# Eight buffers of gathered rows in place of four in the experts of layers 1 and 2, and a later turn of layer 2's second list

## What was changed

`xg`, the ring of gathered rows, grows from four buffers to eight in both layers (`AHEAD`); the rings of weights and of results stay at four. GpSimd issues eight gathers ahead of the loop, and in the loop the gather for n + 8 beside the scatter of n. The loops of layer 1 are unrolled by eight in place of four. In layer 2 the second list is exponentiated and turned after the first group's last expert (n = 31), nothing of the second group is turned or multiplied before, and its first eight gathers are issued in two fours, ahead of the scatters of experts 30 and 31.

```diff
-        self.pool_dmas = [Signal(ctx.enter_context(nc.semaphore(f"pool_dma{n}")), 0) for n in range(6)]
+        self.pool_dmas = [Signal(ctx.enter_context(nc.semaphore(f"pool_dma{n}")), 0) for n in range(10)]
...
             def gather(n):
-                if n >= RING:
-                    pool.wait_ge(y_kept.sem, y_kept.past(n - RING))
-                pool.indirect_dma_start(xg[:, n % RING, :], None, table,
-                                        bass.IndirectOffsetOnAxis(ap=from_i[:, n:n + 1], axis=0)).then_inc(xg_loaded[n % RING].sem, 16)
-
-            for n in range(RING):
+                if n >= AHEAD:
+                    pool.wait_ge(y_kept.sem, y_kept.past(n - AHEAD))
+                pool.indirect_dma_start(xg[:, n % AHEAD, :], None, table,
+                                        bass.IndirectOffsetOnAxis(ap=from_i[:, n:n + 1], axis=0)).then_inc(xg_loaded[n % AHEAD].sem, 16)
+
+            for n in range(AHEAD):
                 gather(n)
             for n in range(PAIRS):
                 pool.wait_ge(y_kept.sem, y_kept.past(n))
-                if n + RING < PAIRS and n > 0:
-                    gather(n + RING)
+                if n + AHEAD < PAIRS and n > 0:
+                    gather(n + AHEAD)
                 if n > 1:
                     pool.wait_ge(added[n % 2].sem, 16 * (n // 2))
                 pool.indirect_dma_start(sums, bass.IndirectOffsetOnAxis(ap=to_i[:, n:n + 1], axis=0),
                                         yo[:, n % RING, :], None, compute_op=ALU.add).then_inc(added[n % 2].sem, 16)
                 if n == 0:
-                    gather(RING)
-            for q in range(RING):
-                pool.wait_ge(xg_loaded[q].sem, 16 * (PAIRS // RING))
+                    gather(AHEAD)
...
                 dve.wait_ge(y_done.sem, y_done.past(n))
-                if q < 2 and ring is not None:
-                    dve.wait_ge(added[q].sem, ring * 32 - 16)
-                elif ring is not None:
-                    dve.wait_ge(added[q % 2].sem, ring * 32)
+                if ring is not None:
+                    dve.wait_ge(added[q % 2].sem, ring * (8 * AHEAD) + 16 * ((q - RING) // 2 + 1))
+                elif q >= RING:
+                    dve.wait_ge(added[q % 2].sem, 16 * ((q - RING) // 2 + 1))
...
+    AHEAD = 8
...
     SECOND = 28
+    LATE = LANES - 2
...
             def gather(n):
                 if n in (0, LANES):
                     pool.wait_ge(index_ready.sem, index_ready.past(n // LANES))
-                if n >= RING:
-                    pool.wait_ge(xt_done.sem, xt_done.past(n - RING))
-                pool.indirect_dma_start(xg[:, n % RING, :], None, table,
-                                        bass.IndirectOffsetOnAxis(ap=from_i[:, n:n + 1], axis=0)).then_inc(xg_loaded[n % RING].sem, 16)
-
-            for n in range(RING):
+                if n >= AHEAD:
+                    pool.wait_ge(xt_done.sem, xt_done.past(n - AHEAD))
+                pool.indirect_dma_start(xg[:, n % AHEAD, :], None, table,
+                                        bass.IndirectOffsetOnAxis(ap=from_i[:, n:n + 1], axis=0)).then_inc(xg_loaded[n % AHEAD].sem, 16)
+
+            for n in range(AHEAD):
                 gather(n)
+            gathers = {n: (n + AHEAD,) for n in range(EXPERTS - AHEAD) if not LANES <= n + AHEAD < LANES + AHEAD}
+            gathers[LATE] = range(LANES, LANES + AHEAD // 2)
+            gathers[LATE + 1] = range(LANES + AHEAD // 2, LANES + AHEAD)
             for n in range(EXPERTS):
-                if n + RING < EXPERTS:
-                    gather(n + RING)
+                for m in gathers.get(n, ()):
+                    gather(m)
                 pool.wait_ge(y_kept.sem, y_kept.past(n))
                 q = n % 2
                 if n > 1:
                     pool.wait_ge(added[q].sem, 16 * (n // 2))
                 pool.indirect_dma_start(sums, bass.IndirectOffsetOnAxis(ap=to_i[:, n:n + 1], axis=0),
                                         yo[:, n % RING, :], None, compute_op=ALU.add).then_inc(added[q].sem, 16)
...
             for n in range(EXPERTS):
-                if n + 1 < EXPERTS:
+                if n + 1 < EXPERTS and n + 1 != LANES:
                     turn(n + 1)
                 gelu(n)
-                if n >= 1:
+                if n >= 1 and n != LANES:
                     keep(n - 1)
-                if n == SECOND - 1:
+                if n == LANES - 1:
+                    keep(n)
                     exp(1)
+                    turn(n + 1)
             keep(EXPERTS - 1)
...
             for n in range(EXPERTS):
+                if n == LANES - 1:
+                    down(n)
+                    turn_slots(1)
+                    turn(n + 1)
+                    up(n + 1)
+                    turn(n + 2)
+                    continue
                 if n + 1 < EXPERTS:
                     up(n + 1)
-                if n + 2 < EXPERTS:
+                if n + 2 < EXPERTS and n + 2 != LANES:
                     turn(n + 2)
                 down(n)
-                if n == SECOND:
-                    turn_slots(1)
```

More of the change, by code:

```diff
@@ L1121, in l1_ffn @@
         wd = s.sb("wd", [F, RING, 2, P])
-        xg = s.sb("xg", [P, RING, TW])
+        xg = s.sb("xg", [P, AHEAD, TW])
         xgt = s.sb("xgt", [P, 2, P])
@@ L1164, in l1_ffn @@
         ring_loaded = [s.sig(f"ring_loaded{q}") for q in range(RING)]
-        added, xg_loaded = s.pool_dmas(core)[0:2], s.pool_dmas(core)[2:2 + RING]
+        added, xg_loaded = s.pool_dmas(core)[0:2], s.pool_dmas(core)[2:2 + AHEAD]
         xt_done = s.sig("xt_done")
@@ L1274, in _ @@
                 if n == 0:
-                    gather(RING)
-            for q in range(RING):
-                pool.wait_ge(xg_loaded[q].sem, 16 * (PAIRS // RING))
+                    gather(AHEAD)
+            for q in range(AHEAD):
+                pool.wait_ge(xg_loaded[q].sem, 16 * (PAIRS // AHEAD))
             for u in range(2):
@@ L1407, in keep @@
                     lanes = slice(b * CAP, (b + 1) * CAP)
-                    last = dve.tensor_scalar(yo[lanes, q, :], ly[lanes, q % 2, 0:P], xg[lanes, q, bass.ds(e + b * PAIRS, 1)],
+                    last = dve.tensor_scalar(yo[lanes, q % RING, :], ly[lanes, q % 2, 0:P], xg[lanes, q, bass.ds(e + b * PAIRS, 1)],
                                              xg[lanes, q, D + EXPERTS:D + EXPERTS + 1], ALU.mult, ALU.mult)
@@ L1412, in ring_body @@
             def ring_body(n0, ring, last=False):
-                for q in range(RING):
-                    if not (last and q == RING - 1):
-                        gate(n0 + q + 1, (q + 1) % RING)
+                for q in range(AHEAD):
+                    if not (last and q == AHEAD - 1):
+                        gate(n0 + q + 1, (q + 1) % AHEAD)
                     keep(n0 + q, q, ring)
@@ L1419, in _ @@
             ring_body(0, None)
-            with dve.Fori(1, PAIRS // RING - 1) as ring:
-                ring_body(ring * RING, ring)
-            ring_body(PAIRS - RING, PAIRS // RING - 1, True)
+            with dve.Fori(1, PAIRS // AHEAD - 1) as ring:
+                ring_body(ring * AHEAD, ring)
+            ring_body(PAIRS - AHEAD, PAIRS // AHEAD - 1, True)
             for q in range(4):
@@ L1500, in ring_body @@
             def ring_body(n0, last=False):
-                for q in range(RING):
-                    if not (last and q == RING - 1):
+                for q in range(AHEAD):
+                    if not (last and q == AHEAD - 1):
                         turn(n0 + q + 1, q + 1)
                     gate(n0 + q, q)
-            with act.Fori(0, PAIRS // RING - 1) as ring:
-                ring_body(ring * RING)
-            ring_body(PAIRS - RING, True)
+            with act.Fori(0, PAIRS // AHEAD - 1) as ring:
+                ring_body(ring * AHEAD)
+            ring_body(PAIRS - AHEAD, True)
         @block.tensor
@@ L1579, in up @@
                 u = q % 2
-                pe.wait_ge(ring_loaded[q].sem, ring * 48 + 48)
+                pe.wait_ge(ring_loaded[q % RING].sem, ring * (48 * AHEAD // RING) + 48 * (q // RING) + 48)
                 pe.wait_ge(xt_kept.sem, xt_kept.past(n))
@@ L1584, in up @@
                     cols = xgt[:, u, b * CAP:(b + 1) * CAP]
-                    pe.matmul(gu[0:F, u, b * CAP:(b + 1) * CAP], wg[:, q, b, :], cols, start=True, stop=True)
-                    last = pe.matmul(gu[0:F, u, P + b * CAP:P + (b + 1) * CAP], wu[:, q, b, :], cols, start=True, stop=True)
+                    pe.matmul(gu[0:F, u, b * CAP:(b + 1) * CAP], wg[:, q % RING, b, :], cols, start=True, stop=True)
+                    last = pe.matmul(gu[0:F, u, P + b * CAP:P + (b + 1) * CAP], wu[:, q % RING, b, :], cols, start=True, stop=True)
                 last.then_inc(gu_done.sem, 1)
@@ L1593, in down @@
                 for b in range(2):
-                    last = pe.matmul(ly[:, u, 0:P], hp[:, u, b * P:(b + 1) * P], wd[:, q, b, :], start=b == 0, stop=b == 1)
```

(24 more changed lines are left out.)

## The computation

```python
# layer 1: 64 experts (96 hidden), 8 a token, at most 64 tokens an expert
topk_w, topk_ids = jax.lax.top_k(softmax(x @ router_w.T), 8)
xb = rows of x gathered by expert                    # (64, 64, 128)
h = silu(xb @ w_gate[e]) * (xb @ w_up[e])
y = h @ w_down[e]
routed = segment_sum(y * weight, token)              # + a shared expert
# layer 2: 48 experts, each takes its best 128 tokens
vals, idx = jax.lax.top_k((xf @ Wr.T).T, cap)        # cap = 128
w = softmax(vals, axis=-1)
xg = xf[idx]
h = gelu(einsum("ecd,esdm->ecsm", xg, W1) + b1)
y = (einsum("ecsm,esmk->ecsk", h, W2) + b2).reshape(E, cap, D) * w
out = zeros_like(xf).at[idx].add(y)
# both: x = x + 0.5 * block(layernorm(x))
```

## Baseline

| | |
|---|---|
| time, median of 3 | 2914.95 us (2908.03 to 2923.42) |
| profiled execution, span | 2904.8 us |
| TensorE (PE) busy | 2229.6 us, 77% |
| VectorE (DVE) busy | 1746.7 us, 60% |
| ScalarE (ACT) busy | 1105.2 us, 38% |
| GpSimd (POOL) busy | 852.2 us, 29% |
| gathers of layer 2, L2005 | 96 of 985 ns, 94.5 us |
| scatters of layer 2, L2017 | 96 of 1588 ns, 152.5 us |
| scatters of layer 1, L1272 | 64 of 1588 ns, 101.7 us |

### Profiler output for the unedited kernel

The page is one execution under the profiler, slowest core; times in us unless marked ns, Lnnn a source line. Parts: engine busy times, 40 slices in busy tenths (PEclk is TensorE's granted clock), DMA queues, the critical chain, the costliest instruction groups (busy, mean ns, idle before and its releaser), DMA issues. The chain is left out here.

```text
span 2904.8 us, 46677 instructions
## 1 busy us (share of the span) xinstructions
PE 2229.6 (77%) x13745; PEld 1703.0 (59%) x13746; DVE 1746.7 (60%) x4315; ACT 1105.2 (38%) x2728; POOL 852.2 (29%) x773
## 2 busy tenths in 40 slices
PE   4978959767477652377799972575999989989999
PEld 3865549746365540266466651464788745547887
DVE  5557965573477348860365568832566678855555
ACT  1753317541045101144444422353333356663332
POOL 2544525446413651276100010475000123201000
PEclk9998959965597556598899986797999989999999
DMA  4120001255604578165322237355000233310000
GB/s 154 40 62 2 1 35 41 62 182 122 181 5 175 112 182 163 35 124 119 92 60 57 47 94 139 73 121 119 1 0 0 63 72 93 91 40 5 7 7 12
DMA packets 282919, 217.01 MB, mean 75 GB/s; under 512 B 103107, under 2 KB 254448, under 8 KB 279696
## 3 DMA queue, kind: packets, MB, share of 16 engines
q1 hardware_dynamic: 248592, 181.06, 23.1%
q0 software_dynamic: 34176, 34.09, 7.2%
HBM read 148.95 MB, written 65.17 MB: 74 GB/s over the span
## 5 line engine op out<-in xcount | busy, mean ns | idle before, releaser
L162 POOL TENSOR_TENSOR fields<-ln_t,power 128x4 f32<-128x4 f32 x96 | 98.1, 1047 | 374.2 <-DVE ln_t L155 374.1
L3366 DVE TENSOR_REDUCE s_mx<-s_sa 128x2 f32<-128x512 f32 x256 | 165.3, 684 | 41.8 <-PE s_sa L3516 40.6
L3446 ACT ACTIVATE s_e<-s_sc 128x512 f32<-128x512 f32 x256 | 149.2, 600 | 85.8 <-PE s_sc L3535 83.0
L3112 PE MATMUL s_z<-s_t,s_mix_h 128*128 128x256 f32 x768 | 171.3, 379 | 0.0
L2017 POOL DMA_INDIRECT acc_dram<-s_yo,s_to_i x96 | 152.5, 1588 | 48.2 <-issue 26.7
L2005 POOL DMA_INDIRECT s_xg<-rows_dram,s_from_i x96 | 94.5, 985 | 223.7 <-DVE s_to_i L2138 195.6
L3112 PEld LDWEIGHTS s_z<-s_t,s_mix_h 128*128 128x128 f32 x768 | 146.0, 190 | 20.5 <-issue 1.0
L2322 PE MATMUL s_hu<-s_xgt,s_w 128*128 128x128 f32 x768 | 122.9, 308 | 8.9 <-issue 7.1
L191 PE MATMUL s_tp<-ident,xn 128*128 128x128 f32 x192 | 39.8, 345 | 109.2 <-DVE xn L181 107.3
L573 DVE SCALAR_TENSOR_TENSOR s_hs<-s_ha,s_b,s_sg 128x128 f32<-128x128 f32 x312 | 87.8, 344 | 50.4 <-issue 29.5
L3162 PE MATMUL s_z<-xnt,s_wt_w 128*128 128x512 f32 x256 | 116.6, 610 | 1.5 <-ACT xnt L197 1.5
(11 more groups left out here) (549 smaller groups left out, 6042.6 us busy)
## 6 DMA issues: line engine op xcount, KB each, us to landing
s_w<-in_L_ffn_W_dram SPq DMA_DIRECT2D x96, 256.0 KB, 3.0
acc_dram<-s_zero SPq DMA_DIRECT2D x32, 512.0 KB, 5.4
s_share<-share_dram SPq DMA_DIRECT2D x32, 512.0 KB, 6.0
fields<-acc_dram SPq DMA_DIRECT2D x16, 512.0 KB, 7.5
table_dram<-s_table_rows SPq DMA_DIRECT2D x2, 3136.0 KB, 10.5
s_wg<-in_L_ffn_w_gate_dram SPq DMA_DIRECT2D x64, 96.0 KB, 2.1
s_wu<-in_L_ffn_w_up_dram SPq DMA_DIRECT2D x64, 96.0 KB, 2.2
s_wd<-in_L_ffn_w_down_dram SPq DMA_DIRECT2D x64, 96.0 KB, 2.2
```

Source lines behind the costliest of these rows:

```text
L162: pool.tensor_tensor(core.rstd[:, tiles], core.ln_t[:, 2, tiles], core.power[:, 0:CT], ALU.pow).then_inc(s.scale_ready.sem, 1)
L3112: last = pe.matmul(bank(n)[:, o, :], weights[:, f, o * P:(o + 1) * P], src[:, f, :], start=f == 0, stop=f == HALF - 1)
L3366: dve.tensor_reduce(mx[:, i, t, 2 * pairs:2 * pairs + 2], sa[:, n % 2, :, :], AX.X, ALU.max).then_inc(max_done.sem, 1)
L3446: act.activation(e[:, n % RING, :, :], sc[:, n % 2, :, :], ACT.Exp).then_inc(exp_done.sem, 1)
```

## Expected

GpSimd's issue of indirect DMAs was taken as the bound, so only its idle counts: 13.8 us (layer 1's holes), 10.2 us (layer 2's first holes) and 2 us (its switch) sum to 26 us, so 2889 us; range 2878 to 2907 us.

## On the chip

About level: a run takes 0.43% less time than it did.

With the change the kernel takes 2902.57 us (median of 20 runs, 2892.87 to 2910.83) against 2915.02 us before (20 runs), a ratio of 0.9957 with a 95% interval of 0.9945 to 0.9968. That is 12.5 us less, where 26 us were forecast.

| loop | before, us | after, us | change | forecast |
|---|---|---|---|---|
| layer 1, first | 109.15 | 106.09 | -3.06 | -6.9 |
| layer 1, second | 108.65 | 105.73 | -2.92 | -6.9 |
| layer 2, first | 163.48 | 159.68 | -3.80 | -6.1 |
| layer 2, second | 161.91 | 158.97 | -2.94 | -6.1 |
| sum | 543.19 | 530.47 | -12.72 | -26.0 |

What follows compares the result with a forecast made beforehand.

Steps and rivals of the forecast that it cites:

- ahead of the first scatter, layer 1: Layer 1, GpSimd's 4.93 us idle before the first scatter: four more gathers, 5.2 us together, fill it; 9.9 us gained.
- ahead of the first scatter, layer 2: Layer 2, GpSimd's 5.73 us idle before the first scatter: four gathers fill 5.1 us a loop, 10.2 us for two.
- the later hole in layer 1: Layer 1, GpSimd's 1.97 us idle at a result delayed by the fifth gather: eight filled buffers close it; 3.9 us gained.
- layer 2's switch to the second list: Layer 2, between lists: 4 us idle for the serial chain, queued work covers TensorE's refill; gain about 1 us a loop.
- the ends of the loops: Loop ends: the extra gathers come back as eight last scatters in a row without gathers between; 0 us gain or loss.
- the steady state: Both loops: GpSimd issues about 3.2 us an expert and waits for nothing else; deeper gathering alone cannot shorten it.
- The forecast's rival: GpSimd idles for chain and refill at the switch, early holes move to the tail: about 2936 us; slower had chance 0.05.

## Looking back

### Why the forecast had the direction right and the size wrong

The forecast was 26 us less, 2889 us; measured were 12.5 us less, 2902.57 us. The table goes by GpSimd's idle time above the usual 0.30 us of issue, in the traces of before and after, summed over the two loops of each layer. The small rest of the gain, 1.5 us, is shorter issues.

| place | forecast gain, us | gain in the traces, us |
|---|---|---|
| ahead of the first scatter, layer 1 | 9.9 | 9.3 |
| ahead of the first scatter, layer 2 | 10.2 | 7.0 |
| the later hole in layer 1 | 3.9 | -2.3 |
| layer 2's switch to the second list | 2 | 1.3 |
| the ends of the loops | 0 | -4.1 |

**The main cause of the measured gain is that gathers fill GpSimd's wait ahead of the first scatter.** In layer 1's first loop this wait went from 4.93 to 0.30 us, the bare issue. With the rest of the change in place and only four gathers ahead, the wait was back at 4.95 us and the kernel took 2914.86 us, 1.0012 of before (0.9994 to 1.0030). So the ring of eight is worth what it puts ahead of the first scatter, and the steady state does not gain, as forecast: there GpSimd issues a gather and a scatter every 3.2 us before and after. The Trainium skill, in "Perfetto Trace Analysis", section "DMA Instruction — SWDGE (GPSIMD)", says that the profiled end of such a DMA is the end of descriptor generation and not the end of the data's movement. The traces agree: scatters of 1.56 us of busy time follow one another every 1.87 us where they wait for nothing, while one that had to wait for a landing started 3.0 us after the end of the row that it waited for.

**The step that failed first: that a ring of eight closes the later hole of layer 1.** Its cause was named rightly, a fifth gather that TensorE had to wait for, and that wait is gone. But 3.21 us of idle stand at nearly the same place. The forecast had no other wait at that place. With eight gathers ahead, TensorE's row for the fourth turned tile was over, and ScalarE, which copies it, started 3.82 us later in the first loop and 3.91 us later in the second, where this handover takes 0.03 to 0.04 us before the change and with four or six gathers ahead. In layer 2 the first result came 2.6 us late by the same kind of handover, which left 2.1 us of the first hole open. In the traces these late signals account for the 3 us short in layer 2's first holes and for the 6 us short in layer 1's later holes, the larger part of the missing 13.5 us.

Why the signals come late is not settled, and it is not the eight gathers alone. The traces of the changed kernel and of the five kernels made from it (four, six and seven gathers ahead, four regions, a pause among the gathers) have late signals in layer 0 too, whose code the change does not touch. There ScalarE's sigmoid waits for a product of TensorE. By the trace's semaphore events that signal came more than 1 us after the end of TensorE's row in 46 to 55 of 78 cases in these six traces, and in the trace of before in none. One case before and one after:

```profile
94.42 1.06 PE L719 MATMUL s_hg<-s_xst,s_w1s 128*128 128x128 f32 x8
...
95.62 1.14 ACT L627 ACTIVATE s_sg<-s_hg,s_b 128x128 f32<-128x128 f32 x4 [0.72 <-PE s_hg L719]
```

```profile
88.65 1.06 PE L719 MATMUL s_hg<-s_xst,s_w1s 128*128 128x128 f32 x8
...
91.00 1.14 ACT L627 ACTIVATE s_sg<-s_hg,s_b 128x128 f32<-128x128 f32 x4 [1.65 <-PE s_hg L719]
```

From the end of TensorE's row to ScalarE's start that is 0.14 us and 1.29 us. Layer 0's two loops together took 288.4 us in the changed kernel's trace, against 286.7 us. The later traces also lack landing events: for each of the third to eighth gathers of layer 1's first loop the changed kernel's trace holds 2 to 5 of 16, where the trace of before has all 16 for each of its gathers there. So something sets the trace of before apart from all later ones, and it may be the recording or the state of the chip as well as the change; no run separates them. The gain by the clock does not rest on that, but the split of the shortfall between these places does. What the kernels do show is where the late signals fall. With four gathers ahead the fourth handover was prompt and the seventh to tenth were 1.0 to 2.4 us late, which cost GpSimd nothing, as it had work queued. Seven gathers gave 0.04 and 1.19 us at the fourth. With a pause after the fourth gather the fourth was prompt and the fifth took 2.7 us, so an unbroken run is not needed. With eight ahead they fall where GpSimd has nothing else to issue.

**The second step that failed: that the extra gathers are given back for nothing at the end.** The forecast let the last scatters follow one another by their issue alone, 1.9 us. They go to two regions of the sums in turn, and each waits for the landing of the one two before. With a gather between every two scatters this is hidden; without, every second scatter idled by some 0.5 to 1.1 us in layer 1. The four ends together got 4.1 us longer, with eight scatters in the row where there had been four. With four regions in layer 2 (two of them are not read back, which leaves half of the experts' results out), so that a scatter waits for the fourth one back, scatters followed every 1.87 us and each loop of layer 2 took 3.0 us less (156.7 and 156.0 us against 159.7 and 159.0 us). That shows the landing to be the pace of the ends; of those 3.0 us, 0.3 us in the first loop and 1.7 us in the second came at the switch to the second list, and 0.7 to 1.0 us a loop had stood at the end before the change too. The Trainium skill, in "DMA: Bandwidth & Descriptors", section "Anatomy of one DMA — SWDGE (gpsimd) path", puts the fixed cost of such a DMA at about 2.0 us, most of it the receipt of the write. The trace is longer: in layer 1's end a scatter could start only 3.0 us after the issue of the scatter two before it was over, 0.3 us of that its own issue.

**What held: the switch in layer 2.** Forecast were 2 us over two loops, on the ground that the second list now comes in series but a queue of gathers and scatters covers TensorE's refill. The traces give 1.3 us. After the first gather of the second list GpSimd had no hole for the next 40 us, though TensorE had run empty. The idle ahead of that gather is 1.21 us in the first loop, most of the forecast 4 us having moved into the scatters in front of it (0.97, 0.65 and 1.41 us), which lie in a row without gathers and wait for landings. (For the 1.41 us the profile names ScalarE, whose result just before waited for the same landing.)

The forecast's rival, a drained switch plus early holes that only move to the end, at 2936 us, did not come: the switch cost less than before, and the ends gave back 4.1 us of the 16.3 us won at the starts.

### What to carry to other kernels

When one engine's issue is the bound, only its holes can be won, and each is to be priced at its new place as well: work pulled forward into the first hole leaves a row of the other kind of work at the end, and what that row waits for (here the landing of an accumulating scatter two before) was hidden by the work that is gone. A hole that is filled lets the engines behind it run earlier, so the handovers between them in that stretch are to be looked at anew before the whole hole is booked as gain. More work put ahead need not bring more: with six gathers ahead layer 1's loops took 104.8 and 105.0 us, with eight 106.1 and 105.7 us. And before a difference between two traces is put down to a change, a stage that the change does not touch is to be compared in both: here layer 0 had the late signals too.

### What the runs showed of the hardware that was not expected

With eight indirect gathers issued ahead, ScalarE's copy started 3.8 to 4.1 us after the end of TensorE's row in place of 0.04 us, at the same handover in all four loops of layer 1 that were traced with it (the changed kernel and the one with four regions); with a pause of 2.8 us among the gathers the fourth was prompt and the next two handovers took 2.4 to 2.7 us. TensorE's own rows went on in between as far as they needed nothing back. Late signals are not bound to these gathers: in layer 0, which the change leaves alone, over half of one kind of handover (46 of 78) was more than 1 us late in the changed kernel's trace and none in the trace of before. What holds them stays open.
